# Softmax denominators of a token attention: from ones-matmuls on TensorE to halved sums on GpSimd, with four pairs in flight

**Profile.** One profiled execution on the slowest core, in us unless ns is written; L12 is line 12 of the kernel. 1 busy time (PEld: TensorE's weight loads), 2 busy tenths in 40 slices (PEclk: granted clock), 3 DMA queues, 4 the chain that ended last, 5 costly groups with the idle time before them and its releaser, 6 DMA issues. The chain is left out here.

```text
span 958.7 us, 20788 instructions
## 1 busy us (share of the span) xinstructions
PE 720.2 (75%) x7932; PEld 484.6 (51%) x7932; DVE 650.3 (68%) x898; ACT 309.9 (32%) x498; POOL 422.4 (44%) x225
## 2 busy tenths in 40 slices
PE   2566659794888898888888888866877759866743
PEld 2344434343666667667666666644555523322221
DVE  2699956776999999999999999953555421001004
ACT  2443423442334333443343343323444321110100
POOL 1443200000899999999999999951111000000000
PEclk9799869996999999999999999977999959887765
DMA  4000010000001000000000000007510079999946
GB/s 101 1 0 0 0 46 0 0 0 13 7 12 35 13 10 9 9 11 11 11 11 11 11 11 12 13 15 245 198 44 23 1 293 399 406 414 419 408 167 211
DMA packets 48889, 86.32 MB, mean 90 GB/s; under 512 B 5232, under 2 KB 32432, under 8 KB 48848
## 3 DMA queue, kind: packets, MB, share of 16 engines
q1 hardware_dynamic: 43248, 81.23, 23.0%
q10 hardware_dynamic: 5600, 4.53, 1.5%
HBM read 76.31 MB, written 9.44 MB: 89 GB/s over the span
## 5 line engine op out<-in xcount | busy, mean ns | idle before, releaser
L789 POOL TENSOR_TENSOR read<-state,q_pos 128x1024 f32<-128x1024 f32 x128 | 301.4, 2358 | 43.7 <-DVE state L884 34.6
L884 DVE TENSOR_TENSOR_SCAN state<-fac,ps_up 128x1024 f32<-128x1024 f32 x128 | 291.6, 2281 | 12.3 <-ACT fac L833 12.3
L833 ACT ACTIVATE fac<-ps_xf 128x1016 f32<-128x1016 f32 x128 | 130.2, 1017 | 232.1 <-PE ps_xf L914 232.1
L914 PE MATMUL ps_up<-hot,utab 64*128 64x128 f32 x2048 | 149.0, 285 | 37.5 <-DVE state L884 35.1
L914 PEld LDWEIGHTS ps_up<-hot,utab 64*128 64x128 f32 x2048 | 127.0, 189 | 88.1 <-DVE state L884 49.5
L914 PE MATMUL ps_xf<-hot,xtab 64*128 64x128 f32 x2048 | 139.2, 275 | 0.0
L914 PEld LDWEIGHTS ps_xf<-hot,xtab 64*128 64x128 f32 x2048 | 127.4, 189 | 0.7
L798 POOL TENSOR_TENSOR utab<-tab 128x1024 f32 (+1 forms) x32 | 64.6, 2020 | 119.3 <-SPq L85 119.3
L955 PE MATMUL ps_o<-read,sel 128*32 128x256 f32 x1024 | 82.0, 393 | 4.2 <-POOL read L789 4.2
L875 DVE TENSOR_TENSOR xtab<-tab,ps_k 128x1024 f32<-128x1024 f32 x64 | 76.5, 1196 | 1.5 <-PE ps_k L906 1.5
L382 POOL TENSOR_TENSOR logit<-score,logc 128x1024 f32<-128x1024 f32 x16 | 37.6, 2353 | 68.1 <-ACT prob L433 44.7
(11 more groups left out here) (198 smaller groups left out, 923.8 us busy)
## 6 DMA issues: line engine op xcount, KB each, us to landing
w_sb<-in_L_ffn_w SPq DMA_DIRECT2D x32, 2048.0 KB, 19.5
rec_out<-osb SPq DMA_DIRECT2D x128, 32.0 KB, 1.5
ao<-rec_out SPq DMA_DIRECT2D x8, 512.0 KB, 4.0
out_dram<-res ACTq DMA_DIRECT2D x8, 512.0 KB, 2.8
tok<-in_x SPq DMA_DIRECT2D x2, 512.0 KB, 8.2
exp_out<-eo SPq DMA_DIRECT2D x8, 128.0 KB
oq<-exp_out SPq DMA_DIRECT2D x2, 512.0 KB, 4.6
w_nat<-in_L_tok_Wq SPq DMA_DIRECT2D x1, 256.0 KB, 9.7
```

The lines of the kernel that those rows point to most:

```text
L789: nc.gpsimd.tensor_tensor(read[n % 2][:], state[n % 4][:].rearrange("p (b i t) -> p b i t", b=2, i=IB), q_pos[x.s][:, :, x.k].unsqueeze(2) ...
L833: nc.scalar.activation(fac[n % 2][:].rearrange("p (n t) -> p n t", t=T)[:, :, 1:], ps_x[:].rearrange("p (n t) -> p n t", t=T)[:, :, 1:], A ...
L884: nc.vector.tensor_tensor_scan(state[n % 4][:], fac[n % 2][:], ps_u[n % 2][:], 0.0, ALU.mult, ALU.add)\
L914: last = nc.tensor.matmul(dst[:, b * 512 + col * T:b * 512 + (col + 1) * T], stationary[rows], pos[rows], start=True, stop=True)
```

**Timings so far.**

- time, median of 3: 963.61 us
- the profiled execution: its time, its span: 960.83 us, 958.7 us
- busy over the whole span: TensorE, VectorE, ScalarE, GpSimd: 75%, 68%, 32%, 44%
- the loop over the pairs: about 29 to 131 us of the span
- VectorE's other operations of one turn: L395, L402, L410, L412: 1.22, 0.42, 0.42, 0.43 us
- TensorE in one turn, from 70.97 us on: projection (L479), context and ones (L471), transposition of the next pair (L461): 1.13, 1.26, 1.09 us
- ScalarE: one copy of 128x256 (L443): 0.39 us

**Computes.**

```python
B, S, E, C, H = (8, 256, 256, 64, 16)   # here: x is (32, 128) token ids of 64 kinds
emb = emb_W.T[input_seq] + emb_b
...
scores = jnp.einsum('bqhd,bkhd->bhqk', q, k) / jnp.sqrt(jnp.float32(d))
probs = jax.nn.softmax(scores, axis=-1)
ctx = jnp.einsum('bhqk,bkhd->bqhd', probs, v).reshape(b, s, e)
attn_out = ctx @ Wo.T + bo
y = attn_out + emb
```

**Patch.** The ones-matmuls and the 128x256 reciprocal go. GpSimd halves the 64 probabilities of each head twice by additions (to 32, then 16), VectorE sums the remaining 16 and inverts the 128x16 sums, ScalarE repeats each inverse over the 16 channels of its head, TensorE transposes these 128x256 in two blocks into the half of the PSUM tile where the denominators were, and ScalarE copies them to SBUF, where VectorE's multiplication reads them. The pipeline gets one stage more, and the order within a turn changes on each engine.

```diff
-        rden = [sbx(f"rden{i}", [P, E]) for i in range(2)]
+        half = [sbx(f"half{i}", [P, H, C // 2]) for i in range(2)]
+        quarter = [sbx(f"quarter{i}", [P, H, C // 4]) for i in range(2)]
+        den = [sbx(f"den_h{i}", [P, H]) for i in range(2)]
+        rden = [sbx(f"rden_h{i}", [P, H]) for i in range(2)]
+        r_rep = [sbx(f"r_rep{i}", [P, H, D]) for i in range(2)]
+        r_sp = [sbx(f"r_sp{i}", [P, KT, P]) for i in range(2)]
...
+        def pairs(t, s, live):
+
+            for back in range(4):
+                yield (t - (back + 1 - s) // 2, (s + back) % 2) if back in live else None
...
         def _(pool):
...
+            def partial_sums(i, s):
+                p = prob[s][:].rearrange("p (h c) -> p h c", c=C)
+                pool.wait_ge(ex_ok[s], START + i + 1)
+                pool.wait_ge(rd_ok[s], START + i)
+                nc.gpsimd.tensor_tensor(half[s][:], p[:, :, 0:C // 2], p[:, :, C // 2:], ALU.add).then_inc(hf_ok[s], 1)
+                pool.wait_ge(hf_ok[s], START + i + 1)
+                nc.gpsimd.tensor_tensor(quarter[s][:], half[s][:, :, 0:C // 4], half[s][:, :, C // 4:], ALU.add)\
+                    .then_inc(dn_ok[s], 1)
+
+            def work(p0, p1, p2, p3):
+                if p0:
+                    logits(*p0)
+                if p1:
+                    partial_sums(*p1)
...
         def _(dve):
...
-            def finish(i, s):
+            def denominators(i, s):
+
+                dve.wait_ge(dn_ok[s], START + i + 1)
+                dve.wait_ge(rr_ok[s], START + i)
+                ch.link(nc.vector.reduce_sum(den[s][:], quarter[s][:], AX.X))
+                nc.vector.reciprocal(rden[s][:], den[s][:]).then_inc(rd_ok[s], 1)
+
+            def normalise(i, s):
 
                 dve.wait_ge(cx_mm[s], START + i + 1)
-                ch.link(nc.vector.reciprocal(rden[s][:], ps_c[s][:, 1].rearrange("p k c -> p (k c)")))
-                nc.vector.tensor_tensor(cx_t[s][:].rearrange("p k c -> p (k c)"),
-                                        ps_c[s][:, 0].rearrange("p k c -> p (k c)"), rden[s][:], ALU.mult)\
-                    .then_inc(cx_ok[s], 1)
+                dve.wait_ge(rs_ok[s], START + i + 1)
+                dve.wait_ge(y_mm[s], START + i)
+                nc.vector.tensor_tensor(cx_t[s][:].rearrange("p k c -> p (k c)"), ps_c[s][:, 0:E],
+                                        r_sp[s][:].rearrange("p k c -> p (k c)"), ALU.mult).then_inc(cx_ok[s], 1)
...
+            def work(p0, p1, p2, p3):
+                if p0:
+                    softmax_input(*p0)
+                if p2:
+                    normalise(*p2)
+                if p1:
+                    denominators(*p1)
+                if p3:
+                    output(*p3)
...
         def _(act):
             def exponential(i, s):
                 act.wait_ge(lg_ok[s], START + i + 1)
                 act.wait_ge(pt_mm[s], START + i)
+                act.wait_ge(hf_ok[s], START + i)
...
+            def repeat_inverse(i, s):
+
+                act.wait_ge(rd_ok[s], START + i + 1)
+                act.wait_ge(rs_mm[s], START + i)
+                nc.scalar.copy(r_rep[s][:], rden[s][:].unsqueeze(2).broadcast_to([P, H, D])).then_inc(rr_ok[s], 1)
+
+            def copy_spread(i, s):
+                act.wait_ge(rs_mm[s], START + i + 1)
+                act.wait_ge(cx_ok[s], START + i)
+                nc.scalar.copy(r_sp[s][:].rearrange("p k c -> p (k c)"), ps_c[s][:, E:2 * E]).then_inc(rs_ok[s], 1)
...
+            def work(p0, p1, p2, p3):
+                if p1:
+                    copy_prob(*p1)
+                if p2:
+                    copy_spread(*p2)
+                if p0:
+                    exponential(*p0)
+                if p1:
+                    repeat_inverse(*p1)
+                if p3:
+                    keep_row(*p3)
...
         def _(pe):
...
+            def spread(i, s):
+
+                pe.wait_ge(rr_ok[s], START + i + 1)
+                pe.wait_ge(rs_ok[s], START + i)
+                for k in range(KT):
+                    last = nc.tensor.transpose(ps_c[s][:, E + k * P:E + (k + 1) * P],
+                                               r_rep[s][:, k * GB:(k + 1) * GB].rearrange("p h d -> p (h d)"), ident[:])
+                last.then_inc(rs_mm[s], 1)
...
+            def work(p0, p1, p2, p3):
+                if p1:
+                    context(*p1)
+                if p2:
+                    project(*p2)
+                if p0:
+                    transpose_prob(*p0)
+                if p1:
+                    spread(*p1)
```

More of the change, by code:

```diff
@@ L181, in token_attention @@
     v_pair = sb("v_pair", [P, HP, 2, D])
-    ones_pair = sb("ones_pair", [P, 2, D])
     base = sb("base", [P, E])
@@ L296, in _ @@
                                     half.unsqueeze(3).broadcast_to([P, HP, 2, D]), ALU.mult)
-            ch.link(nc.vector.tensor_copy(ones_pair[:], row_half[:].unsqueeze(2).broadcast_to([P, 2, D])))
             ch.link(nc.vector.tensor_tensor(base[:], ps[5][:, E:2 * E], bo_b[:], ALU.add))
@@ L349, in token_attention @@
         ps_t = ctx.enter_context(nc.psum_tensor("ps_t", [P, HP * P], F32))
-        ps_c = [ctx.enter_context(nc.psum_tensor(f"ps_c{i}", [P, 2, KT, P], F32)) for i in range(2)]
+        ps_c = [ctx.enter_context(nc.psum_tensor(f"ps_c{i}", [P, 512], F32)) for i in range(2)]
         ps_y = [ctx.enter_context(nc.psum_tensor(f"ps_y{i}", [P, 512], F32)) for i in range(2)]
@@ L356, in par, with turns, run @@
             return [sem(f"{name}{i}") for i in range(2)]
-        sc_ok, lg_ok, ex_ok, pt_mm, pt_ok, cx_mm, cx_ok, y_mm, y_ok, h_ok = (
-            par(n) for n in ("sc_ok", "lg_ok", "ex_ok", "pt_mm", "pt_ok", "cx_mm", "cx_ok", "y_mm", "y_ok", "h_ok"))
+        sc_ok, lg_ok, ex_ok, hf_ok, dn_ok, rd_ok, rr_ok, rs_mm, rs_ok = (
+            par(n) for n in ("sc_ok", "lg_ok", "ex_ok", "hf_ok", "dn_ok", "rden_ok", "rr_ok", "rs_mm", "rs_ok"))
+        pt_mm, pt_ok, cx_mm, cx_ok, y_mm, y_ok, h_ok = (
+            par(n) for n in ("pt_mm", "pt_ok", "cx_mm", "cx_ok", "y_mm", "y_ok", "h_ok"))
         TURNS = PAIRS // 2
[L361 to L365, removed]
+        def pairs(t, s, live):
+            for back in range(4):
+                yield (t - (back + 1 - s) // 2, (s + back) % 2) if back in live else None
+        def turns(work, enter=None):
+            for n in range(4):
+                work(*pairs(n // 2, n % 2, range(0, n + 1)))
+            yield
+            for n in range(1, 4):
+                work(*pairs(TURNS + (n - 1) // 2, (n - 1) % 2, range(n, 4)))
+        def run(eng, work, enter=None, leave=None):
+            prefix = turns(work)
+            next(prefix)
+            with eng.Fori(2, TURNS) as t:
                 if enter:
@@ L368, in turns @@
                 for s in range(2):
-                    work(t, s, True, True, True)
-            return [(TURNS, s, False, s == 0, True) for s in range(2)]
+                    work(*pairs(t, s, range(4)))
+            if leave:
+                leave()
+            for _ in prefix:
+                pass
         @block.sync
@@ L377, in _, with logits @@
         def _(pool):
[L379 to L384, removed]
+            def logits(i, s):
+                pool.wait_ge(ex_ok[s], START + i)
+                nc.gpsimd.tensor_tensor(logit[s][:], score[:],
+                                        logc[:, bass.ds(2 * i + s, 1)].broadcast_to([P, H, C]), ALU.add)\
+                    .then_inc(sc_ok[s], 1)
+            def partial_sums(i, s):
[11 more added lines that the diff above has]
+                    partial_sums(*p1)
+            run(nc.gpsimd, work)
         @block.vector
@@ L413, in output @@
                 nc.vector.tensor_copy(stats6[:, bass.ds(2 * i + s, 1)], bn[s][:].unsqueeze(1))
[L415 to L426, removed]
+            def work(p0, p1, p2, p3):
[7 more added lines that the diff above has]
+                    output(*p3)
+            run(nc.vector, work, lambda t: ch.enter(t, 6, 2), lambda: ch.leave(TURNS))
         @block.scalar
@@ L443, in keep_row @@
                 nc.scalar.copy(h_tab[:, bass.ds(2 * i + s, 1)], yrow[s][:].unsqueeze(1)).then_inc(h_ok[s], 1)
[L445 to L454, removed]
+            def work(p0, p1, p2, p3):
[9 more added lines that the diff above has]
+                    keep_row(*p3)
+            run(nc.scalar, work)
         @block.tensor
@@ L466, in context @@
                 pe.wait_ge(cx_ok[s], START + i)
[L467 to L472, removed]
-                last.then_inc(cx_mm[s], 1)
+                for g in range(HP):
+                    k, q = divmod(g, HP // KT)
+                    last = nc.tensor.matmul(ps_c[s][32 * q:32 * q + 32, k * P:(k + 1) * P],
+                                            v_pair[:, g].rearrange("p s d -> p (s d)"), prob_t[s][:, g],
+                                            start=True, stop=True)
+                last.then_inc(cx_mm[s], 1)
+            def spread(i, s):
```

(4 more changed lines are left out.)

**After the run.** The kernel now needs 1.4% less time.

The kernel with the change takes 949.68 us (median of 4 runs, 948.42 to 955.18); beside it the kernel before took 963.42 (median of 4). The ratio is 0.9863, 95% interval 0.9819 to 0.9907: 13.7 us faster, within the interval of about 9 to 17.4. The profiled execution after took 949.68 us with a span of 948.0.

The account below looks back on a forecast made before the run. VectorE was taken to bound the sixteen-pair loop, 5.63 of 5.64 us a turn. Turns of about 4.75 us, set by a 4.65 us ring, would save 14.4 us, less about 1 for filling and draining: 950 us, range 944 to 957.

Parts of the forecast that it names:

- VectorE bounds the loop: Loop over the sixteen pairs: VectorE's seven operations fill 5.63 of a 5.64 us turn; the other engines idle.
- VectorE's new work, 0.55 us estimated: VectorE's turn: a sum to 128x16 at 0.35 us and a 128x16 reciprocal at 0.2 replace the 1.75 us reciprocal.
- the 4.43 of the forecast: VectorE's operations in one turn after the change: 5.63 - 1.75 + 0.55 = 4.43 us.
- GpSimd's new work, 1.8 us estimated: GpSimd's turn: 768 more outputs at 2.35 us per 1,024 add 1.8 us, making about 4.2.
- What sets the turn: Changed loop: a ring closing once per pair, 4.65 us, a little above VectorE's 4.43, so turns of about 4.75 us.
- Sixteen turns of 0.9 us, less 1 us for filling and draining: Whole loop: 16 x (5.65 - 4.75) = 14.4 us saved; four pairs instead of three give back about 1.
- What follows shifts as a whole: After the loop: everything waits for all rows and shifts together, so the saving reaches the end.
- TensorE falling to its lower clock, the way to a slower kernel: TensorE in these turns: slower projecting and transposing make the ring 6.5 us, about 977 us; slower by over 0.3%: chance 0.05.
- the predicted ring: Once per pair: normalise, project, transpose next probabilities, copy them, copy the spread inverses, with hand-overs, together 4.65 us.

**Why the prediction was right.**

The forecast was 950 us (944 to 957), by taking a 1.75 us reciprocal off VectorE; 949.68 us were measured. **The main cause is the one that was forecast: VectorE's work set the turn, and 1.75 us of it became 0.66.** With only the large reciprocal narrowed to 16 columns in the kernel before, which leaves its output without most of the normalisation, turns fell from 5.74 to 4.30 us and the time to 941.48 us; with four pairs in flight and the new order but the old denominators, the time was 964.95 us, a ratio of 1.0014 to before. So the gain comes from the reciprocal and not from the depth of the pipeline. In that last run a small copy was held by GpSimd as well; but VectorE's own 5.63 us of the 5.74 us turn leave depth alone at most 0.11 us.

Point by point:

- **VectorE bounds the loop.** Right. It was busy 18.99 of 20 us before.
- **VectorE's new work, 0.55 us estimated.** 0.41 for the sum and 0.25 for the reciprocal were measured, 0.66 in all. VectorE's operations of a turn would then add up to about 4.5 us with the copy at its 0.17, near the 4.43 of the forecast.
- **GpSimd's new work, 1.8 us estimated.** 1.27 + 0.74 = 2.01 us. The smaller additions cost more per output (2.31 ns at 1,024, 2.49 at 512, 2.88 at 256), which scaling by length left out. GpSimd's turn is 4.37 us, not 4.2.
- **What sets the turn.** This step was wrong, and that its size came out near was luck. The forecast had a ring of normalising, projecting, transposing the next probabilities, copying them and copying the spread inverses, 4.65 us together, and so turns of 4.75. In the changed kernel that ring takes 3.8 to 3.9 us at full clock (for one, from the normalisation at 76.46 to the end of the next spread's copy at 80.34), since its parts follow more closely than assumed. Turns of 4.81 us over all fifteen, and 4.94 over the last ten, were measured, and most were set by another ring: maximum, subtraction, exponential, GpSimd's halving, the end of a small copy on VectorE, next maximum, 4.87 us in the turn read. VectorE's copy of six statistics could not run beside GpSimd's halving: it took 0.17 us each time before, while in the changed kernel eleven of sixteen took 0.57 to 1.12 us, each ending 0.02 to 0.03 us after a halving. With the copy's source moved to PSUM all sixteen took 0.163 to 0.166 us, though GpSimd was at work, and turns fell from 4.94 to 4.68 us. With the statistics written directly and no wait for them, turns were 4.40 us and the time 939.59 us.
- **Sixteen turns of 0.9 us, less 1 us for filling and draining.** By VectorE's maxima fifteen turns saved 15 x (5.68 - 4.81) = 13.0 us, and draining got shorter, not longer: from the last maximum to the first use of the statistics 13.6 us before and 11.9 after. Together 14.7, against 13.4 forecast. That the time still met 950 so closely is luck too: in the profiled executions the part behind the attention took 832.6 us, 4 more than before.
- **What follows shifts as a whole.** Nearly. The first table operation of the recurrence came 15.4 us earlier (230.7 to 215.3). The span shrank by 10.7 us in the profiled executions and the median by 13.7. What follows the attention varied by 12 us between profiles of the same program there, so the missing part is not put down to the change; the cause of these differences stays open.
- **TensorE falling to its lower clock, the way to a slower kernel.** It shows, but small. The forecast had priced it for all turns, with its ring at 6.5 us. In the changed kernel the granted clock between 50 and 100 us was 0.90 of its upper level of 2.4 GHz, a mean of stretches at that and at 1.2, and in two turns in which it had fallen the predicted ring took 5.5 and 5.2 us. It closed last there, and VectorE waited 0.7 and 0.4 us for the spread inverses; the copy then came late enough to be held hardly at all. With one halving on GpSimd instead of two, and the statistics written directly, four such waits made turns 4.88 us instead of the 4.65 expected.

The mechanism that was missed is one that the Trainium skill describes. "SBUF — State Buffer", section "Who interferes with whom", says that VectorE and GpSimd share a pair of SBUF ports as an exclusive lock, that a copy is one of the VectorE operations that can need this pair when its operands meet certain conditions, and that whichever of the two engines issues first then has it for the whole instruction while the other waits. The traces agree: 0.17 us became 0.61 behind a halving and, with the old denominators in the new order, 1.38 behind a logit addition, and 0.17 again with the source in PSUM. Before the change the order of the turn kept the two apart: all sixteen copies took 0.17 us.

**What to carry to other kernels.**

When work moves to an idle engine, look not only at its own sum but at which small operations of the busy engine will now fall beside it: here a copy of six numbers, 0.17 us alone, was held in most turns for the rest of a GpSimd instruction. Together with the wait at the end of the loop's body it kept back about 0.5 of the 1.3 us by which a turn could become shorter (5.74 us before, 4.94 with the change, 4.40 without copy and wait). Look at an instruction that grew without being touched, and compare its end with the ends of the other engines' instructions. The cure was to drop the copy and a wait that nothing needed, which brought another 10 us (939.59 us, against 949.68 with the change alone), and then GpSimd's 4.37 us a pair is the limit.

**What the runs showed of the hardware that was not expected.**

- A VectorE copy of 128x6 from SBUF to SBUF took 0.17 us alone and up to 2.38 us (with the old denominators in the new order) when it began during a GpSimd addition of two SBUF operands. VectorE's maximum, sum, subtraction with the maxima in PSUM, and statistics beside the same additions kept their times (1.22, 0.41, 1.22 and 0.43 us).
- TensorE's granted clock between 70 and 90 us was 0.91 before, 0.93 after, 0.84 with one halving and 1.00 with 4.40 us turns; eight transpositions took 1.04 us in turns at full clock and up to 1.90 in others.
